# 1x1 products in four 32-row tiles, read straight from the high and low halves

**Trace summary.** How to read it: one execution, slowest core, us unless ns; L and a number is a source line. 1 busy time by engine, 2 the same in 40 slices (tenths; PEclk the granted TensorE clock), 3 DMA queues, 4 the chain that set the end, 5 groups by cost and what they waited for, 6 DMA issues and landing times.

```text
span 314.2 us, 9290 instructions; the slowest of 8 cores (306.5 to 314.2 us)
## 1 busy us (share of the span) xinstructions
PE 276.3 (88%) x4044; PEld 205.2 (65%) x4044; DVE 176.4 (56%) x334; ACT 179.7 (57%) x344; POOL 29.5 (9%) x44
## 2 busy tenths in 40 slices
PE   0978986999878879999989999988899989999982
PEld 0928574888767869575558556666766668666661
DVE  0688232256137976063487366997903359368944
ACT  1455373432549987378687483554846787740740
POOL 5000000111301040000000000600050000000200
PEclk9986996999998995699995899999999999999998
DMA  6999999983657594036860147509424440320015
GB/s 159 323 346 332 348 331 346 326 285 104 221 191 235 120 172 137 9 92 170 232 174 2 35 113 165 107 2 216 199 51 120 117 119 4 75 59 2 0 47 224
DMA packets 25880, 49.57 MB, mean 158 GB/s; under 512 B 3270, under 2 KB 15272, under 8 KB 23792
## 3 DMA queue, kind: packets, MB, share of 16 engines
q1 hardware_dynamic: 25080, 48.61, 53.6%
q10 hardware_dynamic: 504, 0.25, 0.3%
q0 software_dynamic: 256, 0.13, 0.2%
HBM read 30.29 MB, written 4.72 MB: 111 GB/s over the span
## 4 chain that ended last, share of the span: by engine, by line
PE 59%; DVE 16%; ACT 7%; issue 6%; DMA 6%; SPq 3%; POOL 1%; ACTq 0%; DVEq 0%; POOLq 0%
PE bank L852 20%; PE bank L842 8%; PE bank L1075 6%; PE bank L913 3%; PE bank L1098 3%; PE bank L995 3%; DMA rotate_sb<-in_rotate 3%; PE bank L979 3%; PE bank L737 3%; ACT xk L1263 2%; PE bank L1114 2%; DVE o_sb L1672 2%; PE bank L800 2%; PE bank L750 2%; DVE o_sb L1643 2%
## 5 line engine op out<-in xcount | busy, mean ns | idle before, releaser
L852 PE MATMUL bank<-xk,T 128*64 128x256 f32 x768 | 102.6, 421 | 2.5 <-ACT xk L1263 2.5
L852 PEld LDWEIGHTS bank<-xk,T 128*64 128x64 f32 x768 | 61.4, 140 | 41.8 <-issue 10.2
L1309 ACT ACTIVATE qks<-bank 64x512 f32<-64x512 f32 x64 | 37.9, 592 | 29.7 <-PE bank L852 29.3
L1603 DVE TENSOR_TENSOR qks<-qks 128x512 f32<-128x512 f32 x32 | 20.5, 687 | 43.7 <-DMA qks<-qks 43.7
L842 PE MATMUL bank<-w,xs 96*128 96x48 f16 x1088 | 37.0, 194 | 5.0 <-ACT xk L1263 2.2
L842 PEld LDWEIGHTS bank<-w,xs 96*128 96x128 f16 x1088 | 35.0, 103 | 8.7 <-issue 5.2
L1263 ACT ACTIVATE xk<-bank 128x480 f32<-128x480 f32 x60 | 32.5, 574 | 9.7 <-PE bank L842 8.9
L1595 DVE COPY xk<-bank 128x480 f32<-128x480 f32 (+1 forms) x52 | 30.7, 624 | 10.7 <-PE bank L842 8.8
L737 PE MATMUL bank<-fh_sb,xt 128*128 128x128 f32 x128 | 17.6, 308 | 7.3 <-DMA xt<-in_x_by_row 7.3
L737 PEld LDWEIGHTS bank<-fh_sb,xt 128*128 128x128 f32 x128 | 17.5, 224 | 7.2 <-issue 7.2
L1075 PE MATMUL bank<-Wm,bd 128*32 128x128 f32 x512 | 17.8, 292 | 3.4 <-issue 3.2
(11 more groups left out here) (130 smaller groups left out, 362.2 us busy)
## 6 DMA issues: line engine op xcount, KB each, us to landing
Wm<-in_mix_w SPq DMA_DIRECT2D x16, 1024.0 KB, 26.8
xt<-in_x_by_row SPq DMA_DIRECT2D x8, 512.0 KB, 11.3
x<-in_x SPq DMA_DIRECT2D x8, 512.0 KB, 5.5
qks<-qks SPq DMA_DIRECT2D x64, 64.0 KB, 2.0
qks<-qks SPq DMA_DIRECT2D x32, 128.0 KB, 2.3
out_y<-x SPq DMA_DIRECT2D x7, 512.0 KB, 5.6
xs<-xl SPq DMA_DIRECT2D x8, 272.0 KB, 5.9
T<-in_toep_v SPq DMA_DIRECT2D x4, 512.0 KB, 4.2
```

Source lines behind the costliest of these rows:

```text
L852: last = nc.tensor.matmul(bank[to][64 * e:64 * e + 64, i * NP:(i + 1) * NP], T[:, g * GC + ch, t, :], xk[:, ch, :, t:t + PB].rearrange("p ...
L1309: last = nc.scalar.activation(dst[e][u % RING][64 * e:64 * e + 64], bank[4 + ty][64 * e:64 * e + 64, :], ACT.Copy)
L1603: last = nc.vector.tensor_tensor(KS[e][u % RING], QQ[e][u % RING], KS[e][u % RING], ALU.mult)
```

**Old kernel.**

| | us |
|---|---|
| median of 2 runs | 315.75 (312.91 to 318.6) |
| profiled execution, time | 316.29 |
| its span on the slowest core | 314.2 |
| PE / DVE / ACT / POOL busy | 276.3 / 176.4 / 179.7 / 29.5 |
| spans of the 8 cores | 306.5 to 314.2, clock 0.931 to 0.979 |
| stationary and moving operands of the 1x1 products | 96x128 and 96x48, f16, x1088 |

**Task.**

```
x = x + L0_conv(group_norm(x))    # spectral convolution: rfft2, 32x32 modes mixed over channels, irfft2
x = x + L1_conv(group_norm(x))

def L1_conv(x):                   # x: 16 x 32 channels x 128 x 128
    q  = conv2d(conv2d(x, q_w), q_dw)        # 1x1, then 3x3 per channel
    k, v = split(conv2d(conv2d(x, kv_w), kv_dw))   # 1x1, then 7x7 per channel
    out = ifft2(fft2(patches(q)) * fft2(patches(k))).real   # 8x8 patches
    out = layer_norm_over_channels(out) * v
    return conv2d(out, proj_w) + proj_b      # 1x1
```

**Change tried.** xs is gone. xh and xl each get 8 more rows at every band's edges (a band then has 40 rows), filled from the neighbouring bands by four copies that take both halves at once: VectorE for the first image, GpSimd for the second. A product reads the 32 partitions of one band, in one of four row tiles, and writes a PSUM bank of its own; for every window and band three products accumulate (xh with w_hi, xh with w_lo, xl with w_hi), so a pass has 816 products of 32 rows. The PSUM tiles are again 28, in 7 rounds of four. The first round of the first pass stands ahead of the last two tap fills, and VectorE copies three more tap fills.

```diff
-XR = PS * (RB - 1) + WR
+XR = HQ + WR - PS
...
-WIN = RB * TILES
+WIN = RB // HL * TILES
 PER = BANK // GC
-FILLS = -(-WIN // PER)
+ROUNDS = -(-WIN // PER)
+FILLS = HL * ROUNDS
 
 
...
-PW_BANK = (2, 3, 1, 0)
-PW_NEXT_BANK = (6, 4, 2, 3)
+PW_BANK = ((4, 5, 6, 0, 2, 3, 1, 7), (2, 3, 1, 0, 4, 5, 6, 7))
+PW_NEXT_BANK = (6, 4, 2, 3, 1, 0, 7, 5)
...
-T_DVE = [1]
+LAST_T = T_FILLS - 2
+T_DVE = [1, 11, 13, 15]
...
-        w16 = sb(ctx, "w16", [3 * C, NCH], F16)
+        w_hi = sb(ctx, "w_hi", [P, NCH], F16)
+        w_lo = sb(ctx, "w_lo", [P, NCH], F16)
...
-        xs = sb(ctx, "xs", [3 * C, TILES, XR, PS], F16)
+        halves = sb(ctx, "halves", [P, 2, TILES, XR, PS], F16)
+        xh, xl = halves[:, 0], halves[:, 1]
...
+        def edges():
+
+
+            t = halves[:, :, :, :, :].rearrange("p a t r c -> p (a t) r c")
+            above = [(slice(2 * C, 4 * C), slice(0, 2 * C)), (slice(C, 2 * C), slice(2 * C, 3 * C))]
+            return ([(t[to, :, 0:PAD, :], t[frm, :, HQ:HQ + PAD, :]) for to, frm in above] +
+                    [(t[to, :, PAD + HQ:XR, :], t[frm, :, PAD:PAD + XR - PAD - HQ, :]) for frm, to in above])
+
...
-        def sp_xs(sp, b, d):
-
-
-            if d:
-                sp.wait_ge(pw_filled, b * (G * FILLS) + G * FILLS * d)
-            def load(s, src, a, z, hl):
-                sp.dma_start(xs[s * C:(s + 1) * C, a:z, PAD + hl * HQ:PAD + (hl + 1) * HQ, :],
-                             src[GROUP[hl] * C:(GROUP[hl] + 1) * C, a:z, :, :]).then_inc(xs_in[hl], 16)
-
-            n = b * 2 + 2 * d
-            sp.wait_ge(xh_made, n + 1)
-            for hl in range(HL):
-                load(0, xh, 0, XH_SPLIT, hl)
-            sp.wait_ge(xh_made, n + 2)
-            for hl in range(HL):
-                load(0, xh, XH_SPLIT, TILES, hl)
-                if d:
-                    load(2, xh, 0, TILES, hl)
-            sp.wait_ge(xl_made, b + d + 1)
-            if b + d > 0:
-                sp.wait_ge(xl_made_pool, b + d)
-            sp.wait_ge(pads_zero, n + 2)
-            for hl in range(HL):
-                load(1, xl, 0, TILES, hl)
 
...
+        def pool_edges(pool):
+
+
+            pool.wait_ge(xh_made, 4)
+            pool.wait_ge(xl_made, 2)
+            pool.wait_ge(xl_made_pool, 1)
+            for n, (to, frm) in enumerate(edges()):
+                nc.gpsimd.tensor_copy(to, frm).then_inc(edges_pool, 1)
+                pool.wait_ge(edges_pool, n + 1)
 
...
+        def pw_copied(b, d, g, f):
+
+            if f in PW_ACT[g]:
+                nc.tensor.wait_ge(pw_act, b * N_ACT + copied(PW_ACT, d, g, f))
+            else:
+                nc.tensor.wait_ge(pw_dve, b * N_DVE + copied(PW_DVE, d, g, f))
+
+        def pw_bank_free(b, d, g, f):
+
+            pe = nc.tensor
+            to = pw_bank_of(d, g, f)
+            if f >= 8:
+                pw_copied(b, d, g, f - 8)
+            elif g == 1:
+                if f == 0 and b == 0:
+                    pe.wait_ge(x1_added, 8 * B)
+                    pe.wait_ge(gn_chain, GN_LINKS + 2)
+                if to in (4, 5):
+                    pe.wait_ge(qk_out, b * 16 + 2 * GU)
+                elif to in (6, 7):
+                    pe.wait_ge(o_out, b * 8 + GU - 2)
+                    pe.wait_ge(sq_made, b * 8 + GU - 2)
+            elif not d and to in ROW_BANK:
+                pe.wait_ge(bt_made, 4 * (B - 1) + ROW_BANK.index(to) + 1)
+            elif not d:
+                last_fill = max(k for k in range(T_FILLS) if T_BANK[k % 4] == to)
+                if last_fill in T_DVE:
+                    pe.wait_ge(t_dve, T_DVE.index(last_fill) + 1)
+                else:
+                    pe.wait_ge(t_act, T_ACT.index(last_fill) + 1)
+            elif f >= 4:
+                pe.wait_ge(pj_added, b * 8 + 8)
+            elif f >= 2:
+                pe.wait_ge(pj_added, b * 8 + 6)
+            else:
+                pe.wait_ge(zt_out, b * 8 + 8)
+
         def pe_pw(b, d, g, r):
 
 
-
             pe = nc.tensor
-            if g == 0:
-                for hl in range(HL):
-                    if hl in XS_GROUP[r]:
-                        pe.wait_ge(xs_in[hl], 16 * (XS_LOADS[hl] * (b + d + 1) - 1))
-                        if not d:
-                            pe.wait_ge(xs_copied, 2 * hl + 2)
-
-            if (b, d, g, r) == (0, 0, 1, 0):
-                pe.wait_ge(x1_added, 8 * B)
-                pe.wait_ge(gn_chain, GN_LINKS + 2)
-            if r >= 4 or g == 1:
-                g0, r0 = (g, r - 4) if r >= 4 else (0, max(k for k in range(FILLS) if k % 4 == r))
-                if r0 in PW_ACT[g0]:
-                    pe.wait_ge(pw_act, b * N_ACT + copied(PW_ACT, d, g0, r0))
+            if g == 0 and r == 0:
+                if d:
+                    pe.wait_ge(edges_pool, 4)
                 else:
-                    pe.wait_ge(pw_dve, b * N_DVE + copied(PW_DVE, d, g0, r0))
-            elif not d and PW_BANK[r] in ROW_BANK:
-                pe.wait_ge(bt_made, 4 * B)
-            elif not d:
-                pe.wait_ge(t_act, T_ACT.index(max(f for f in T_ACT if T_BANK[f % 4] == PW_BANK[r])) + 1)
-            elif d and r >= 2:
-                pe.wait_ge(pj_added, b * 8 + 6)
-            elif d:
-                pe.wait_ge(zt_out, b * 8 + 8)
-            for k, w in enumerate(range(PER * r, min(PER * r + PER, WIN))):
-                rb, p = divmod(w, TILES)
-                last = nc.tensor.matmul(pw_bank(d, r)[:, k * GC:(k + 1) * GC],
-                                        xs[:, p, PS * rb:PS * rb + WR, :].rearrange("k r c -> k (r c)"),
-                                        w16[:, g * GC:(g + 1) * GC], start=True, stop=True)
-            last.then_inc(pw_filled, 1)
+                    pe.wait_ge(edges_dve, 1)
+                    pe.wait_ge(edges_zero, 8)
+            for q in range(HL):
+                pw_bank_free(b, d, g, HL * r + q)
+            n = min(PER, WIN - PER * r)
+            for k in range(n):
+                rb, p = divmod(PER * r + k, TILES)
+                for step, (x, w) in enumerate(((xh, w_hi), (xh, w_lo), (xl, w_hi))):
+                    for q in range(HL):
+                        rows = slice(C * GROUP[q], C * GROUP[q] + C)
+                        last = nc.tensor.matmul(pw_bank(d, g, HL * r + q)[:, k * GC:(k + 1) * GC],
+                                                x[rows, p, PS * rb:PS * rb + WR, :].rearrange("k r c -> k (r c)"),
+                                                w[rows, g * GC:(g + 1) * GC], start=(step == 0), stop=(step == 2))
+                        if k == n - 1 and step == 2:
+                            last.then_inc(pw_filled, 1)
 
...
-            pe_taps(range(ROWS_T, T_FILLS))
-
+            pe_taps(range(ROWS_T, LAST_T))
             pe.wait_ge(w16_chain, 3)
-            for r in range(FILLS):
+            pe_pw(0, 0, 0, 0)
+            pe_taps(range(LAST_T, T_FILLS))
+            for r in range(1, ROUNDS):
                 pe_pw(0, 0, 0, r)
...
             act.wait_ge(normal, 2 * i + 2)
-                act.wait_ge(inv_filled, (i - 1) * UNITS + UNITS - 2)
+                act.wait_ge(pw_filled, G * FILLS)
...
-        def pw_out(d, r):
-
+        def pw_out(d, g, f):
+
+            r, q = divmod(f, HL)
             n = min(PER, WIN - PER * r)
-            return (xk[:, :, :, :].rearrange("p c r t -> p c (r t)")[:, :, PER * r:PER * r + n],
-                    pw_bank(d, r)[:, 0:n * GC].rearrange("p (k c) -> p c k", c=GC))
+            return (xk[:, :, :, :].rearrange("p c r t -> p c (r t)")[:, :, WIN * q + PER * r:WIN * q + PER * r + n],
+                    pw_bank(d, g, f)[:, 0:n * GC].rearrange("p (k c) -> p c k", c=GC))
 
...
-            act_taps(act, range(XH_T, T_FILLS))
+            act_taps(act, [f for f in T_ACT if XH_T <= f < LAST_T])
             for r in PW_ACT[0]:
+                if r == HL:
+                    act_taps(act, [f for f in T_ACT if f >= LAST_T])
...
-        def dve_xs(dve):
+        def dve_edges(dve):
 
 
             dve.wait_ge(xh_made, 2)
-            for hl in range(HL):
-                for a, z in ((0, PB), (PB, TILES)):
-                    nc.vector.tensor_copy(xs[2 * C:3 * C, a:z, PAD + hl * HQ:PAD + (hl + 1) * HQ, :],
-                                          xh[GROUP[hl] * C:(GROUP[hl] + 1) * C, a:z, :, :]).then_inc(xs_copied, 1)
+            dve.wait_ge(xl_made, 1)
+            for to, frm in edges():
+                last = nc.vector.tensor_copy(to, frm)
+            last.then_inc(edges_dve, 1)
 
...
             dve_xl(dve, 0)
-            dve_xs(dve)
+            dve_edges(dve)
+            dve_taps(dve, [f for f in T_DVE if XH_T <= f < LAST_T])
             for r in PW_DVE[0]:
+                if r == HL + 1:
+                    dve_taps(dve, [f for f in T_DVE if f >= LAST_T])
                 dve_pw(dve, 0, 0, 0, r)
```

(75 more changed lines are left out.)

**Estimate beforehand.** The prediction took the chain to the last xs transfer to bound the first pass's start, and copies and products, nearly level, the passes. About -5 us there, -1 in two passes and +1 in two gave 316 - 5 = 311 us, range 300 to 334.

**After the run.** New time over old: 1.196, so slower.

| | before | after |
|---|---|---|
| median, us | 319.13 (10 runs, 312.91 to 322.86) | 381.94 (13 runs, 375.08 to 385.18) |
| span of the slowest core, us | 314.2 | 373.9 |
| PE / DVE / ACT busy, us | 276.3 / 176.4 / 179.7 | 289.8 / 175.5 / 175.6 |
| instructions in the profile | 9,290 | 13,656 |
| q8, instruction packets | 32, 0.52 MB | 49, 0.80 MB |

The changed kernel is slower: ratio 1.196, 95% interval 1.179 to 1.214. In some executions of either kernel the cores of one die have a lower granted clock and take longer; the ratio leaves such runs out, and the profiled core after (core 4) was on such a die (0.828 against 0.851 on the other).

What follows compares the result with a forecast made beforehand.

Steps and rivals of the forecast that it cites:

- 6.5 to 10.6 us against the copies' 8.6: In each pass of 1x1 products: 816 products at 8 to 13 ns, set against ScalarE's copy time.
- The rival that the prediction named: In the passes: 25 ns floor per load and product, 20.4 us a pass, about 355 us; slower by over 2% had 0.29.
- Five microseconds from the transfers that went away: Before the first pass's end: about -5 us from missing xs transfers and ScalarE's lighter load.
- the sum: Whole kernel: about -5 us by the first pass's end, -1 in each of two passes, +1 in each of two others.
- One microsecond back in each half-clock pass: In the two passes at half clock, the first among them: -1 us each.
- one microsecond more: In each of the two other passes: +1 us, as copies start only after a round of 120 products.
- the unchanged copies: In the passes: the number of PSUM copies stays at 28 a pass; ScalarE's 15 take 574 ns each.
- no later pass had waited for xs: In the passes after the first: they don't wait for xs, so removing its transfers brings no second gain.

**Why the prediction was wrong.**

The prediction was 311 us, with the range 300 to 334, and the kernel took 381.94 us against 319.13 before.

**The main cause: TensorE used up its instructions faster than they came.** The change makes 816 products of 32 rows out of 272 of 96 rows in each of four passes. Each product is two instructions, a weight load and a matmul, and they come in packets of 16 KB, 256 instructions, one in each 3.4 to 4.2 us, about 3.7 on average, when TensorE waits for them. A pass of 1,632 instructions needs 1,632/256 x 3.7 = 23.6 us; the passes took 23.3 to 23.6 us (26.0 for the first, which has two tap fills inside) where they had taken 9.7 to 11.7, 53.4 us of the 59.7 us by which the span grew. What shows it: in the changed kernel TensorE stops for about 2.1 us after each 127 products. With a third of the products (272 a pass) the time falls to 325.81 us. With those 272 products and four extra weight loads for each, so that the count of instructions is the changed kernel's again, it is back at 381.64 us, and the stops follow each 42 or 43 products, 256 instructions. With 4 moving columns in two products of three it stays at 378.91 us.

The Trainium skill, "Runtime: NRT & Kernel Launch", section "Instruction fetch mechanics", says that instructions are fetched in blocks of 16 KiB, 256 instructions, while the one before runs. The traces agree on the block (0.80 MB in 49 packets, and stops each 256 instructions). It also says that the fetch is hidden, since dispatch is slower than the fills. That does not hold here: products that run at 12.4 ns a pair of instructions in a burst stood for about 2.1 us in each 3.7.

**The step that failed** is the time of a pass, "6.5 to 10.6 us against the copies' 8.6". It came from an estimate of 8 to 13 ns a product, times 816. It multiplied the price of one product by the count and took it for granted that the engine is fed. The price itself was right: a burst of 127 took 1.57 us, 12.4 ns a product. What was missed is a second limit in parallel, 3.7/256 = 14.5 ns an instruction or 29 ns a product, which does not shrink with the tile. The kernel before ran near it: 123 products recorded in 4 us are 32.5 ns each. On its core 5 the first pass took 15.6 us against 10.4 to 12.1 on the other cores: behind 93 products TensorE stood for 4.64 us with the releaser "issue" (start us, us, what; in brackets the idle time before it).

```profile
109.65 3.07 PE L842 MATMUL bank<-w,xs 96*128 96x48 f16 x93
117.36 7.09 PE L842 MATMUL bank<-w,xs 96*128 96x48 f16 x179 [4.64 <-issue]
```

The DMA engines were 96% busy in the first 2 us of that stop, then one packet of instructions came, from 114.84 us on for 1.07 us, and the products went on at 117.36 us. In the changed kernel a burst likewise starts 1.2 to 1.5 us behind the end of a packet (183.62 us and 1.32 us long, burst at 186.18). So the limit was already met before the change, there as a packet that came late. The profiled core had a hint as well, 117 small column-tiled products of the spectral stage and then 3.19 us of "issue"; that it has the same cause was not tested.

```profile
43.34 3.47 PE bank L1075 x117
46.80 3.19 issue
```

The rival that the prediction named, a floor of 25 ns for each load and product and 355 us, was near in size, though as a floor on each product it was not what happened: products ran at 12.4 ns and then stopped. A slower kernel had been given a chance of 0.29, and 355 us lay outside the range.

**Five microseconds from the transfers that went away** were mis-sized. The prediction took the transfers into the stacked operand xs off the path before the first pass. That pass started 1.7 us earlier (113.38 against 115.08 us), not 5. The products no longer waited for a DMA, but TensorE had its own work ahead of them: the chain of waits after goes through products of the spectral stage, short ScalarE copies and tap fills to 113.45 us.

```profile
105.13 3.16 PE bank L763 x107
...
111.18 2.27 PE bank L1143 x64
113.45 1.07 PE bank L848 x118
```

With a third of the products the first pass ended at 123.98 us against 126.75 before, so 2.8 us is what was to be had there.

**A cost that the sum left out is the clock behind the passes.** With a third of the products, where the supply no longer holds the passes back, the kernel is still no faster than the one before (ratio 1.0045, interval 0.9986 to 1.0105). By the mean of the eight cores its passes take 42.2 us together against 43.5, and the first starts 1.8 us earlier, but the four stretches behind the passes take 160.0 us against 155.1. TensorE is busy for 1.41 us of 4 in its third pass where it had been for 3.67, the granted clock there is 0.50 where it had been 1.00, and the next stage starts at that clock. What this costs is seen on the stage behind the first pass, in which TensorE is busy throughout: in that kernel it took 33.99 us at granted clock 0.93; in the kernel before it took 33.89 us on the profiled core at 0.94 and 32.1 us on the six cores at 1.00. So the 311 us was not reached either where the supply did not bind. That the clock makes the whole of these 4.9 us was not measured by itself.

**"One microsecond back in each half-clock pass"** did not come, and the clock went the other way. TensorE was busy for 1.57 us of 4 in the passes, and the granted clock, at 0.81 to 1.00 for the first 100 or more products, fell to 0.50 in all four and stayed there (means 0.56 to 0.63), where the third and fourth had been at 1.00. It was still 0.50 in the first 4 us of the next stretch and 0.73 in the 4 us after: 32 depthwise products behind pass 4 took 6.55 us instead of 4.20. By the Trainium skill, "TensorE: Matmul & The Clock Gate", section "What's actually happening", the clock has two levels, 1.2 and 2.4 GHz, and rises after sustained work; the trace agrees with the levels (0.50 and 1.00) and with the late rise. In the passes it costs little, since the supply bounds them: a burst at granted clock 0.50 leaves more than 1.8 us idle in each 3.7. The "one microsecond more" of the third and fourth pass came out mixed with a third of the products, 11.6 us against 9.8 and 9.0 against 9.7.

**Right** were the unchanged copies (574 ns a copy of ScalarE before, 560 after, 28 a pass) and that no later pass had waited for xs: on the profiled core the one wait of these products for it, 1.6 us, was at the first pass.

**What to carry to other kernels.**

Count the instructions beside the work. If a change splits products into smaller ones, compare the instructions of a stretch, at the 14.5 ns each that this case measured on TensorE, with the time that the stretch is to take; here 544 instructions needed 7.9 us of a 10 us pass, and 1,632 needed 23.6. Then look at the stage behind the one that you made lighter for TensorE: at granted clock 0.94 instead of 1.00 such a stage of 32.1 us took 33.9 here. In a profile the mark of this limit is idle time put down to "issue" that recurs every 256 instructions of TensorE, wherever the program's rounds end, while the engines behind wait for TensorE.

**What the runs showed of the hardware.**

- Alternating between products of 32 rows and of 96 rows was dear. In the kernel with two 32-row products ahead of each 96-row one, such a group took 0.30 us, and the whole 601.24 us instead of 321.49. The Trainium skill, "TensorEngine Tiling (Array Packing)", section "Key Properties", states that a change of the tiling mode drains TensorE; these groups, with two changes in each 0.30 us, agree. The small products also wrote a PSUM column that the 96-row product then overwrote, so the price of the change alone is not isolated. In the changed kernel such changes are few, at the ends of passes and fills.
- Waits on a semaphore that had long been reached were not free on TensorE: with four ahead of each 32-row product, products started 230 ns apart and the kernel took 545.27 us instead of 325.81.
- Row tiles do run side by side: 12.4 ns a product of 128 stationary and 48 moving f16 columns within a burst at granted clock 0.50, against 37 ns for the 96-row product at that clock. At granted clock 1.00 the first 60 products of a burst took 0.63 us, 10.5 ns each.
